# Splitting three groups of weights on ScalarE and VectorE instead of GpSimd

## What was changed

GpSimd no longer splits weights. ScalarE writes the rounded parts with a copy, VectorE the rests with a subtraction, each in a step of its own in the engine's list. The weights, the products and all else stay as they were.

```diff
 "gpsimd"
-        b0.presets a0.window b1.presets a1.window a0.split_fc1 c0.split_w1 b0.split_qk b0.qk0 b0.qk1 b0.qk2
+        b0.presets a0.window b1.presets a1.window b0.qk0 b0.qk1 b0.qk2
 "scalar"
-        a0.hid3/e a0.queries a0.keys a1.turn1 a1.hid0 ...
+        a0.hid3/e a0.queries a0.keys a0.split_fc1 a1.turn1 a1.hid0 ...
-        a1.probsT/2 a0.fc1_0 a0.fc1_1 a0.fc1_2 a0.fc1_3 a1.turn2 a1.turn2/1 a0.gelu a1.fc1_0 a1.fc1_1 a1.fc1_2
-        a1.fc1_3 b0.turn1 a1.gelu b0.qk0 ...
+        a1.probsT/2 a0.fc1_0 a0.fc1_1 a0.fc1_2 a0.fc1_3 b0.split_qk a1.turn2 a1.turn2/1 a0.gelu a1.fc1_0 a1.fc1_1 a1.fc1_2
+        a1.fc1_3 c0.split_w1 b0.turn1 a1.gelu b0.qk0 ...
 "vector"
-        ... a1.scale1 a0.queries a0.keys a0.emb
+        ... a1.scale1 a0.queries a0.split_fc1 a0.keys a0.emb
-        a1.scale3 a0.fc2 a0.last a1.attn a0.result b0.norm1 ...
+        a1.scale3 b0.split_qk a0.fc2 a0.last a1.attn a0.result b0.norm1 ...
-        b0.s9/1 b0.s10 b0.s10/1 b1.qk0 b0.s11 b0.s11/1 b1.qk1 b0.maxT ...
+        b0.s9/1 b0.s10 b0.s10/1 b1.qk0 c0.split_w1 b0.s11 b0.s11/1 b1.qk1 b0.maxT ...
 GpSimd
-                    g.tensor_scalar(F1H[:, :], FW[:, 0:H0], 1.0, 0.0, ALU.mult, ALU.add).then_inc(f1_split.sem, 1)
-                    g.wait_ge(f1_split.sem, 1)
-                    g.tensor_tensor(F1L[:, :], FW[:, 0:H0], F1H[:, :], ALU.subtract).then_inc(f1_split.sem, 1)
...
-                g.tensor_scalar(WH[:, lo:hi], WS[:, lo:hi], 1.0, 0.0, ALU.mult, ALU.add).then_inc(signal.sem, 1)
-                g.wait_ge(signal.sem, 1)
-                g.tensor_tensor(WL[:, lo:hi], WS[:, lo:hi], WH[:, lo:hi], ALU.subtract).then_inc(signal.sem, 1)
 ScalarE
+            def round_weights(into, of, signal):
+                s.activation(into, of, ACT.Copy).then_inc(signal.sem, 1)
...
+                    yield "a.split_fc1"
+                    s.wait_ge(ffw_loaded.sem, 16)
+                    round_weights(F1H[:, :], FW[:, 0:H0], f1_split)
+                    yield "b.split_qk"
+                    s.wait_ge(split_loaded.sem, 16)
+                    lo, hi = S_AT["qk"]
+                    round_weights(WH[:, lo:hi], WS[:, lo:hi], qk_split)
+                    yield "c.split_w1"
+                    s.wait_ge(split_loaded.sem, 16)
+                    lo, hi = S_AT["w1"]
+                    round_weights(WH[:, lo:hi], WS[:, lo:hi], w1_split)
 VectorE
+            def rest_of_weights(name, signal):
+                lo, hi = S_AT[name]
+                v.wait_ge(signal.sem, 1)
+                v.tensor_tensor(WL[:, lo:hi], WS[:, lo:hi], WH[:, lo:hi], ALU.subtract).then_inc(signal.sem, 1)
...
+                        yield "a.split_fc1"
+                        v.wait_ge(f1_split.sem, 1)
+                        v.tensor_tensor(F1L[:, :], FW[:, 0:H0], F1H[:, :], ALU.subtract).then_inc(f1_split.sem, 1)
+                    yield "b.split_qk"
+                    rest_of_weights("qk", qk_split)
+                    yield "c.split_w1"
+                    rest_of_weights("w1", w1_split)
```

More of the change, by code:

```diff
@@ L145 @@
         a0.split_hid a0.tanh a0.turn1 a1.tanh a0.hid0 a0.hid0/e a0.hid1 a0.hid1/e a0.hid2 a0.hid2/e a0.hid3
-        a0.hid3/e a0.queries a0.keys a1.turn1 a1.hid0 a1.hid0/e a1.hid1 a1.hid1/e a1.hid2 a1.hid2/e a1.hid3
+        a0.hid3/e a0.queries a0.keys a0.split_fc1 a1.turn1 a1.hid0 a1.hid0/e a1.hid1 a1.hid1/e a1.hid2 a1.hid2/e a1.hid3
         a1.hid3/e a0.exp a1.queries a0.probsT a0.probsT/2 a1.keys a1.exp a0.turn2 a0.turn2/1 a1.probsT
-        a1.probsT/2 a0.fc1_0 a0.fc1_1 a0.fc1_2 a0.fc1_3 a1.turn2 a1.turn2/1 a0.gelu a1.fc1_0 a1.fc1_1 a1.fc1_2
-        a1.fc1_3 b0.turn1 a1.gelu b0.qk0 b0.qk0/k b0.qk1 b0.qk1/k b0.qk2 b0.qk2/k b0.qk3 b0.qk3/k b1.turn1
+        a1.probsT/2 a0.fc1_0 a0.fc1_1 a0.fc1_2 a0.fc1_3 b0.split_qk a1.turn2 a1.turn2/1 a0.gelu a1.fc1_0 a1.fc1_1 a1.fc1_2
+        a1.fc1_3 c0.split_w1 b0.turn1 a1.gelu b0.qk0 b0.qk0/k b0.qk1 b0.qk1/k b0.qk2 b0.qk2/k b0.qk3 b0.qk3/k b1.turn1
         b1.qk0 b1.qk0/k b1.qk1 b1.qk1/k b1.qk2 b1.qk2/k b1.qk3 b1.qk3/k b0.st0 b0.st0/1 b0.st0/2 b0.st1
@@ L173 @@
         a0.rstd1 a1.root a0.rstd1.0 a1.root.0 a0.rstd1.1 a1.root.1 a0.rstd1.2 a1.root.2 a0.scale1 a1.clamp
-        a0.turn1 a1.norm1 a1.rstd1 a1.rstd1.0 a1.rstd1.1 a1.rstd1.2 a1.scale1 a0.queries a0.keys a0.emb
+        a0.turn1 a1.norm1 a1.rstd1 a1.rstd1.0 a1.rstd1.1 a1.rstd1.2 a1.scale1 a0.queries a0.split_fc1 a0.keys a0.emb
         a0.scores a1.turn1 a0.scores/1 a0.scores/2 a1.queries a0.probsT a0.recip a0.attend a0.moments2 a1.keys
@@ L177 @@
         a1.probsT a1.recip a0.attn a1.attend a1.moments2 a1.rstd2 a1.rstd2.0 a1.rstd2.1 a1.rstd2.2 a1.scale2
-        a1.scale3 a0.fc2 a0.last a1.attn a0.result b0.norm1 b0.rstd1 b0.rstd1.0 b0.rstd1.1 b0.rstd1.2
+        a1.scale3 b0.split_qk a0.fc2 a0.last a1.attn a0.result b0.norm1 b0.rstd1 b0.rstd1.0 b0.rstd1.1 b0.rstd1.2
         b0.scale1 a1.fc2 b0.bias a1.last b0.turn1 a1.result b1.norm1 b1.rstd1 b1.rstd1.0 b0.qk0 b1.rstd1.1
@@ L181 @@
         b0.s3 b0.s3/1 b0.s4 b0.s4/1 b0.s5 b1.turn1 b0.s5/1 b0.s6 b0.s6/1 b0.s7 b0.s7/1 b0.s8 b0.s8/1 b0.s9
-        b0.s9/1 b0.s10 b0.s10/1 b1.qk0 b0.s11 b0.s11/1 b1.qk1 b0.maxT b1.qk2 b0.maxT/0 b0.maxT/1 b0.maxT/2
+        b0.s9/1 b0.s10 b0.s10/1 b1.qk0 c0.split_w1 b0.s11 b0.s11/1 b1.qk1 b0.maxT b1.qk2 b0.maxT/0 b0.maxT/1 b0.maxT/2
         b0.maxT/3 b1.qk3 b1.values b1.s0 b1.s0/1 b1.s1 b1.s1/1 b1.s2 b1.s2/1 b1.s3 b1.s3/1 b1.s4 b1.s4/1 b1.s5
@@ L595, in pool_a @@
                     link.end()
[L596 to L600, removed]
-                    g.tensor_scalar(F1H[:, :], FW[:, 0:H0], 1.0, 0.0, ALU.mult, ALU.add).then_inc(f1_split.sem, 1)
-                    g.wait_ge(f1_split.sem, 1)
-                    g.tensor_tensor(F1L[:, :], FW[:, 0:H0], F1H[:, :], ALU.subtract).then_inc(f1_split.sem, 1)
[L605 to L609, removed]
-                g.tensor_scalar(WH[:, lo:hi], WS[:, lo:hi], 1.0, 0.0, ALU.mult, ALU.add).then_inc(signal.sem, 1)
-                g.wait_ge(signal.sem, 1)
-                g.tensor_tensor(WL[:, lo:hi], WS[:, lo:hi], WH[:, lo:hi], ALU.subtract).then_inc(signal.sem, 1)
             def pool_c(b):
[L615 to L619, removed]
+                return
+                yield
             def pool_b(b):
@@ L629, in pool_b @@
                     g.memset(l.M[:, :, :, :], 0.0).then_inc(l.presets.sem, 1)
-                if b == 0:
-                    yield "b.split_qk"
-                    split("qk", qk_split)
                 for p in range(4):
@@ L1017, in act_a @@
                                  bias=col("bk2", i)).then_inc(l.kq_hi.sem, 1)
+                if b == 0:
+                    yield "a.split_fc1"
+                    s.wait_ge(ffw_loaded.sem, 16)
+                    round_weights(F1H[:, :], FW[:, 0:H0], f1_split)
                 yield "a.exp"
@@ L1221, in dve_a @@
                                            in1=l.KQH[:, i, :], op0=ALU.add, op1=ALU.subtract).then_inc(l.kq_lo.sem, 1)
+                    if b == 0 and nth == 0:
+                        yield "a.split_fc1"
+                        v.wait_ge(f1_split.sem, 1)
+                        v.tensor_tensor(F1L[:, :], FW[:, 0:H0], F1H[:, :], ALU.subtract).then_inc(f1_split.sem, 1)
                 yield "a.emb"
```

## The computation

```python
h = tanh_embedding(conv9(x) * scale_of_window)            # L0_tok, relu(tanh(..) + bias)
h = h + attn0(layernorm(h))      # hidden layers Wk1, We1 (128->512, relu), then Wk2 (keys, queries), We2; softmax over tokens
h = h + ffn0(layernorm(h))       # x_attn = ln @ attn_w.T + b + x; fc1 (128->512), gelu, fc2, next_w, gelu
h = h + attn1(layernorm(h))      # 8 heads of 16; q, k, v from qkv_w
h = h + ffn1(layernorm(h))       # router, top 2 of 8 experts; W1 (128->256), gelu, W2; all experts computed, then weighted
```

## Where the time went without the edit

| | before |
|---|---|
| time, median of 3 (lowest to highest) | 381.75 us (380.94 to 381.95) |
| the profiled execution's span, slowest core (all cores) | 379.1 us (374.3 to 379.1) |
| busy, share of the span: PE, DVE, ACT, POOL | 85%, 70%, 49%, 17% |
| chain of waits, share of the span: PE, DVE, ACT | 53%, 32%, 7% |
| 22.0 to 33.6 us: PE, DVE, POOL busy; granted clock of PE | 0.01, 11.32, 10.04 us; 0.50 |
| 26.0 to 30.0 us: mean busy share of the DMA engines | 0.03 |
| 36.0 to 41.0 us: PE busy; its granted clock (1.00 from 42.0 us) | 5.00 us; 0.50 |
| 111.0 to 130.0 us: PE, DVE, ACT, POOL busy | 16.97, 17.82, 9.14, 7.79 us |

### One profiled run, no edit

How to read it: one execution, slowest core, us unless ns; L and a number is a source line. 1 busy time by engine, 2 the same in 40 slices (tenths; PEclk the granted TensorE clock), 3 DMA queues, 4 the chain that set the end, 5 groups by cost and what they waited for, 6 DMA issues and landing times.

```text
span 379.1 us, 5543 instructions; the slowest of 8 cores (374.3 to 379.1 us)
## 1 busy us (share of the span) xinstructions
PE 321.5 (85%) x1964; PEld 258.8 (68%) x1964; DVE 264.8 (70%) x881; ACT 185.2 (49%) x385; POOL 62.7 (17%) x85
## 2 busy tenths in 40 slices
PE   2903999788769699989999999898998998989994
PEld 2902787665438555567988998687896455578994
DVE  2898333788898976677873497899999825576332
ACT  0301445343724665573527364848567567337441
POOL 9573000000532500301200000006141000000000
PEclk9965799899956899989999999999999999699998
DMA  6960000000000000000000000000000000000001
GB/s 149 318 217 2 0 0 3 0 0 3 0 0 0 0 3 0 3 0 2 2 2 0 2 0 3 20 2 1 0 3 3 18 0 3 0 2 0 2 1 40
DMA packets 3331, 7.57 MB, mean 20 GB/s; under 512 B 428, under 2 KB 2408, under 8 KB 3048
## 3 DMA queue, kind: packets, MB, share of 16 engines
q1 hardware_dynamic: 3304, 7.23, 6.5%
HBM read 6.48 MB, written 0.75 MB: 19 GB/s over the span
## 4 chain that ended last, share of the span: by engine, by line
PE 53%; DVE 32%; ACT 7%; issue 3%; DMA 2%; SPq 1%; DVEq 0%; ACTq 0%
PE P L717 5%; PE PC L968 5%; PE P L842 5%; PE P L865 5%; DVE KZ L1335 4%; DVE MX L1351 4%; PE P L881 4%; PE P L656 3%; PE P L968 3%; PE P L658 3%; PE P L657 3%; DVE HC L1440 3%; DMA WS<-in_split_w 2%; PE P L727 2%; ACT ET L1087 2%
## 5 line engine op out<-in xcount | busy, mean ns | idle before, releaser
L1351 DVE TENSOR_REDUCE MX<-P 124x1 f32<-124x367 f32 x96 | 44.6, 530 | 4.0 <-PE P L842 3.9
L1087 ACT ACTIVATE ET<-P 124x372 f32<-124x372 f32 (+1 forms) x96 | 40.4, 495 | 11.1 <-PE P L881 9.9
L1116 ACT ACTIVATE G<-PC,C 128x372 f32<-128x372 f32 x48 | 27.0, 574 | 30.1 <-PE PC L658 29.8
L968 PE MATMUL PC<-W,G 128*124 128x128 f32 x288 | 37.4, 274 | 0.9 <-ACT G L1116 0.9
L842 PE MATMUL P<-KZ,Q 128*124 128x372 f32 x96 | 34.0, 421 | 3.9 <-DVE V L1342 3.5
L968 PEld LDWEIGHTS PC<-W,G 128*124 128x124 f32 x288 | 35.4, 186 | 1.9 <-ACT G L1116 1.2
L881 PE MATMUL P<-Q,KZ 128*124 128x372 f32 (+1 forms) x96 | 32.8, 391 | 2.2 <-ACT ET L1087 1.9
L583 POOL TENSOR_TENSOR GATE<-GATE 128x1 f32<-128x1 f32 x19 | 4.7, 245 | 176.6 <-ACT QKF L1068 170.8
L1067 ACT ACTIVATE QKR<-P,C 128x372 fp32r<-128x372 f32 x32 | 18.6, 581 | 19.4 <-PE P L658 13.8
L842 PEld LDWEIGHTS P<-KZ,Q 128*124 128x124 f32 x96 | 19.3, 209 | 12.0 <-DVE MX L1351 6.3
L881 PEld LDWEIGHTS P<-Q,KZ 128*124 128x124 f32 (+1 forms) x96 | 16.5, 184 | 13.7 <-ACT ET L1087 10.2
(11 more groups left out here) (218 smaller groups left out, 761.2 us busy)
## 6 DMA issues: line engine op xcount, KB each, us to landing
WS<-in_split_w SPq DMA_DIRECT2D x1, 1536.0 KB, 15.5
W<-in_weights SPq DMA_DIRECT2D x1, 1280.0 KB, 18.8
W<-in_weights SPq DMA_DIRECT2D x1, 896.0 KB, 10.9
XX<-in_x SPq DMA_DIRECT2D x8, 95.5 KB, 6.3
FW<-in_ffw SPq DMA_DIRECT2D x1, 514.5 KB, 12.3
WS<-in_split_w SPq DMA_DIRECT2D x1, 512.0 KB, 8.6
out<-HC SPq DMA_DIRECT2D x4, 124.0 KB
W<-in_weights SPq DMA_DIRECT2D x1, 448.0 KB, 5.6
```

Of the source, the lines that this page charges most:

```text
L968: mm = pe.matmul(tm((e + 1) % 2, k.PC)[:, c, :], chunk(k.G1[:, (2 * e + j) % 4, :], c), w("w2", 2 * e + j), start=(j == 0), stop=(j == 1))
L1087: s.activation(l.ET[0:rows, h % ET_HEADS, k, :], l.P[0:rows, st_bank(i), 0:NT], ACT.Exp, scale=FACTOR).then_inc(l.exp1.sem, 1)
L1116: s.activation(k.G1[:, t % 4, :], k.PC[:, bank, 0:NT], ACT.Gelu, bias=col("b1", t))\
L1351: v.tensor_reduce(l.MX[:, u // CH, u % CH:u % CH + 1], l.P[0:TP, (1 + u) % 3, 0:L], AX.X, ALU.max)\
```

## On the chip

The edit saved 1.2% of the run time.

| | before | after |
|---|---|---|
| time, median (lowest to highest), 4 runs each | 381.35 us (380.55 to 381.95) | 376.98 us (376.41 to 377.59) |
| ratio, 95% interval | | 0.9877 (0.9848 to 0.9906) |
| profiled execution's span, slowest core (all cores) | 379.1 us (374.3 to 379.1) | 375.1 us (372.8 to 375.1) |

The kernel is 4.4 us (1.2%) faster; the interval leaves out "no change". From the page of after: busy times, the granted clock in 40 slices, and the chain by engine.

A forecast was written before the change was run, and what follows sets the result against it. The prediction took a serial VectorE chain in batch 0's first layernorm, held up by GpSimd, as the bound where the change acts first. It summed 381.75 - 9.8 + 1.2 + 2.4 = 375.5 us and forecast 375.4 us, between 372.0 and 378.4.

The forecast's parts named there:

- The collision: Batch 0's first layernorm on VectorE: GpSimd's wide operations stretch five steps; without them each returns to 0.16 us, 9.8 us off.
- TensorE's clock: At half for most hidden products after the idle stretch, which gets shorter but does not vanish; no gain counted.
- The qk subtraction: VectorE's qk rest, 1024 columns, before batch 0's fc2 bias that TensorE's next products wait for: 1.2 us, all on the path.
- The w1 subtraction: VectorE's w1 rest, 2048 columns, among batch 0's score maxima: about 2.4 us, counted whole, though part may hide.
- ScalarE's roundings and fc1's rest: ScalarE rounds in gaps before it would wait anyway; VectorE subtracts fc1's rest while waiting for the keys; both counted free.

## Review

### Why the time fell by 4.4 us, and not more

The main cause of the outcome: the change took GpSimd's wide weight splits off a stretch in which VectorE's 3-element steps of batch 0's first layernorm were the only path. Those steps had been held for up to 4.48 us each instead of 0.16 us. This was worth 9.7 us: so much the kernel before gains (371.74 us) when its splits stay on GpSimd and only start later. The change's own qk subtraction on VectorE gave 4.4 us of it back (with that alone moved, 372.57 us), and the remaining 0.8 us go with the w1 and fc1 work.

- **The collision.** The prediction took five stretched steps, 10.59 us, back to 0.16 us each and so counted 9.8 us. All steps are at most 0.17 us after the change, and the rounded activations behind the chain (`XHa`) came 10.6 us sooner on core 4 (23.88 for 34.51 us), of which 0.7 us is that the chain began sooner in that execution (layernorm statistics from 17.25 us, before from 17.91 us). Two runs show that this is cause and not coincidence: with the w1 split alone put back on GpSimd early the kernel took 382.78 us, with the same work behind one wait, at 43.8 us where VectorE is idle, 376.71 us. And with all three splits left on GpSimd but moved into two idle stretches of VectorE the kernel before took 371.74 us, 9.7 us less. The size of the term was right. TensorE's clock, for which the prediction counted no gain, gave a little: on core 4 the way from `XHa` to the first keys and queries took 11.0 us in place of 11.4 us.
- **What decides how much it costs.** Each GpSimd operation held the VectorE instruction that met it until its own end (4.47 beside 4.49 us). So the price depends on what meets it. On core 2 of before the last step of the chain had just begun when the w1 split began, at 22.45 us, and in place of the chain's steps the three instructions of the scaling were caught, and behind them two steps of batch 1 (0.98 and 2.17 us):

```profile
17.45 0.68 DVE L1159 BATCH_NORM_STATS2 stA<-HA 124x6 f32<-124x128 f32 x3
...
22.51 6.61 DVE L1208 TENSOR_SCALAR NA<-HA,mvA,smA 124x128 f32<-124x128 f32 x3
```

  That core's `XHa` came at 30.1 us against 34.5 us on core 4, and its span was 374.5 against 379.1 us; after the change the same two cores have 372.8 and 374.5 us. The gain of the slowest core, which is the metric, is larger here than that of the luckiest one. With the w1 split alone put back on GpSimd, two cores whose chain was over before it began had spans of 373.2 and 371.7 us, the six others 376.6 to 380.5 us. The Trainium skill, "VectorE: DVE Perf Modes", section "Two Vector instructions with no wait between them", calls the second SBUF read interface, used by two-input instructions and by one-input ones in a 2-port mode, "shared with GpSimd"; "GPSIMD Engine Reference", section "Key points", says that contention is with just those. The traces agree as far as they go. In all six of them every VectorE instruction that began well inside a split of GpSimd and read two SBUF tensors, or was a TENSOR_SCALAR on one, was held (50 of 50). `KQL`, the rests of keys and queries, with one operand in PSUM and one in SBUF, took 0.61 us beside a running GpSimd subtraction, its usual time (8 of 8), and the layernorm statistics (BATCH_NORM_STATS2), which read one SBUF tensor, took their usual 0.68 us for three (core 2 of before, from 17.45 us, beside GpSimd's subtraction of 17.29 to 18.56 us). In which mode the held TENSOR_SCALAR instructions ran, no run here shows.
- **The qk subtraction: the step that failed.** The prediction counted 1.2 us for it, its own duration (1.22 us measured, so that was right), and said of TensorE's clock only that the first idle stretch gives nothing back. It put at nothing what a 1.2 us longer wait does to the clock further on. After the change TensorE's granted clock fell to 0.50 (1.2 GHz) around batch 1's fc1 on all eight cores, where before it stood at 1.00 through those products, and they took 0.51 us each instead of 0.33 us. With this one split moved into VectorE's idle time the kernel took 372.57 us: the term is 4.4 us, not 1.2 us. In its stage it is 4.3 us on most cores: 1.2 us of its own and about 3.1 us of slower products. The rest of the agreement is partly chance, since the median core's span fell by 6.3 us with the subtraction moved, as a later stretch at half clock was gone on six cores but not on the slowest.
- **The w1 subtraction.** Predicted as 2.4 us, all on the path. In its own stage it cost that: 2.29 us long, and 2.0 us of the lead lost there. In the measured time, taking it away gave only 0.3 us (376.71 us with the w1 split on GpSimd late): the stage got 2.7 us shorter, and half of the cores, the slowest among them, took 2.5 us more later, with TensorE's clock low for longer. Between 372.57 us (qk moved) and 371.74 us (nothing on ScalarE and VectorE) there are 0.8 us: with w1's subtraction on VectorE the score stage took 18.8 us in place of 16.2 us on most cores, but on six cores what followed, up to batch 3's `XHc`, took 212.4 us or less in place of 214.1 us or more. The term was too large for the metric by about 1.6 to 2.1 us.
- **ScalarE's roundings and fc1's rest** were counted as free. This held. The 1.05 and 1.90 us roundings of qk and w1 were done 2.65 and 0.89 us before the input of ScalarE's next step came. fc1's rest did not fit into the wait for the keys: it came between ScalarE's rounding of the keys and their rest, which started 1.73 us after the rounding in place of 0.60 us. But the first score maxima were done 5.3 us after that rounding with it and without it, on all cores.

In sum: from 371.74 us with the collision gone and nothing added, 0.8 us for the w1 and fc1 work and 4.4 us for qk lead to the measured 376.98 us. The terms after 371.74 us are differences between runs, so their sum comes out by construction and proves nothing by itself. The prediction's 375.4 us came within 1.6 us partly by luck, because 3.2 us too little for qk stood against about 1.6 us too much for w1. (Its written sum, 381.75 - 9.8 + 1.2 + 2.4, is 375.55 us; the forecast takes 375.4 us.) What stays open is what makes the clock fall on single cores: with the qk split moved, one core in eight (8.5 us in place of 7.1 us for that stretch) still met it, with pauses no longer than those before the change, and so did one in eight with all splits on GpSimd late.

### What to carry to other kernels

Look in the timeline for narrow VectorE steps that last as long as a GpSimd instruction beside them; before moving such work to another engine, try moving it in time, since one wait that puts it into VectorE's idle stretch can be worth more than a new home for it. Price an instruction put ahead of something that TensorE waits for by its duration and by what TensorE's clock does in the longer pause: here 1.2 us cost 4.4 us of the time. And when the metric is the slowest core, read every core's milestones, because a gain of the median core (1.7 us here) may not reach the time (0.3 us).

### What the runs showed of the hardware

- One GpSimd operation held one VectorE instruction until its end, narrow or wide: 3 elements took 1.90 and 4.47 us beside GpSimd operations of 1.90 and 4.49 us, and one of 384 elements (0.36 us by itself) 4.62 us beside one that ended at 28.8 us. This met instructions with two SBUF inputs and TENSOR_SCALAR on SBUF.
- Not held were a VectorE instruction with one operand in PSUM and one in SBUF (0.61 us beside a GpSimd subtraction of 2.35 us) and BATCH_NORM_STATS2 on one SBUF tensor (three in 0.68 us beside a subtraction of 1.27 us).
- GpSimd's split of 1024 columns took 1.05 + 2.35 us and that of 2048 columns 1.91 + 4.5 us; ScalarE's roundings took 1.05 and 1.90 us, VectorE's subtractions 1.22 and 2.29 us.
- TensorE's granted clock fell from 1.00 to 0.50 on one core and stayed on another whose pauses were the same within 0.01 us. A wait longer by 1.2 us made it fall on 24 of 24 cores, without that wait it fell on 2 of 24.
